# Another table of due times for the same instructions of a cross-attention and mixture-of-experts kernel

## The chip, the cores and the metric

The kernel runs on one core of one Trainium2 chip, as one launch of one program. A core has a matrix engine (TensorE, here PE, with its weight loads as PEld), three more compute engines (VectorE or DVE, ScalarE or ACT, GpSimd or POOL), and SyncE (SP), which issues transfers here. Each engine takes its instructions in the order in which they are written and waits at a semaphore until what it needs is there; the engines run beside each other. The 16 DMA engines carry the transfers between the chip's memory and the core's on-chip memories.

The metric is the time of one execution in microseconds (us), as the device measures it. Less is better.

## What is computed

There are 16 sequences of 256 tokens with 256 features in float32. Each has its own context of 77 rows. A normalised x attends to the context with 16 heads, the result is added to x with a gate, and a feed-forward block follows with two shared experts for every token and, for each token, the best 4 of 16 routed experts:

```python
def _L0_xattn_ref(query, key, value, ..., attn_mask, Wq, bq, Wk, bk, Wv, bv, Wo, bo):
    ...
    scores = jnp.einsum('bhtd,bhsd->bhts', q, k) * scale
    scores = scores + attn_mask[None, None, :, :]
    ...
    probs = jax.nn.softmax(scores, axis=-1)
    out = jnp.einsum('bhts,bhsd->bhtd', probs, v)
    ...
    return out @ Wo.T + bo

def _L0_ffn_ref(x, shared_up, shared_down, routed_up, routed_down, router_w):
    ...
    shared = jnp.einsum('tse,she->th', jax.nn.gelu(up_s, approximate=False), shared_down)
    probs = jax.nn.softmax(xt @ router_w.T, axis=-1)
    topk_p, topk_i = jax.lax.top_k(probs, TOP_K)
    ...
    return (shared + routed).reshape(b, s, h)
x = x + jnp.tanh(g_xattn[0]) * _L0_xattn_ref(_layernorm(x, axis=-1), ctx_1024, ctx_1024, ...)
x = x + jnp.tanh(g_ffn[0]) * _L0_ffn_ref(_layernorm(x, axis=-1), ...)
```

## The kernel before

**Tiling.** The 4096 tokens are eight groups of 512, each of two sequences and four tiles of 128 tokens. The groups 0 to 4 (tiles 0 to 19) are segment 0, the groups 5 to 7 (tiles 20 to 31) are segment 1. Each segment makes one list of its tokens by expert. The lists are cut into blocks of 128 rows, and two blocks are a pair: segment 0 has the pairs 0 to 47, segment 1 the pairs 48 to 79. A pair's two experts and row addresses are read from a table, so the instructions don't depend on which tokens went where.

**Steps.** All the work is cut into named steps, each on one engine, with an index of group, tile or pair in brackets.

- PE, attention: K and V (context), XT (transposes of x), Q, S (scores, four heads each), PT (transposes of the probabilities), PV (probabilities times values, one tile), OT and O (output of the heads, half a group). PE, experts: X2 (transposes of the rows after the second normalisation), R (router logits of a group), RK (line 1366; the ranks of the group's tokens within their experts), U and W (shared experts, up and down). PE, pairs: TURN (line 1378; transposes of a pair's rows), UP and DOWN.
- ACT: EXP (lines 733 to 737, the exponentials), copies out of PSUM, the GELU behind U and UP (lines 773 to 783), and the result of every even pair (line 785, DOWN).
- DVE: S and MAX (mask and maximum), LN1, LN2 and LN2B (normalisations), ROWS (line 883; the attention's residual, of one group, into the buffer x_res), GATE and IDX (top 4 and slots), TABLE, STAGE (line 1087; one pair's weights into place), the result of every odd pair (line 1102, DOWN), SUM (line 1112; one tile's five rows per token, four experts and one residual, added). ROWS(g) waits until an earlier X1 that used the same buffer has landed.
- POOL: RT1 and RT2 (line 1171, roots for the normalisations), SCAT (lines 1174 to 1179; four indirect transfers that scatter a tile's rows into the expert lists), SPREAD (lines 1183 to 1189; two indirect transfers that scatter a pair's result to its tokens).
- SP: transfers only. XIN and MASKIN (inputs), KB and VB (context blocks, 8 and 12 transfers each), X1 (lines 585 to 589; a group's residual rows out), TABLE1 (line 593), PADS (lines 596 to 602; 16 transfers that fill the ends of the lists), TABLE (line 607; the table back in), RIN (lines 609 to 629; a pair's rows in), FETCH (lines 631 to 644; a tile's five rows per token, 640 KB), STORE (lines 648 to 650; a tile out).

**Rings.** RIN(q) waits until SPREAD(q - 10) has landed, the taking of pair q's result until SPREAD(q - 4) has (line 785 and line 1102), FETCH(i) until STORE(i - 4) has. The first RIN of a segment waits for the table, for PADS and for all the scatters of the segment (line 609 on); the first FETCH of a segment waits for its last SPREADs.

**What sets the order.** Nothing is decided at run time. A planner's result is written into the kernel as a table, `DUE` (line 84), which gives each step of each engine a due time in units of 10 ns. Line 296 on sorts each engine's steps by it, and this sorted list is the order of that engine's instructions. `place_units` (line 311) then deals the eight PSUM banks to PE's steps in PE's order, each time the bank whose taker is due first. So a due time has effect only through the order (and the banks): an instruction runs when its engine has come to it and its semaphores are there, be that before or after the time written.

```python
    ORDER[_engine] = [(_step, _idx) for _, _, _step, _idx in sorted(_all)]
```

Of the kernel before, what the change touches and what calls it, by code (L numbers as in the profile page):

```python
# [1505 lines left out]
```

How the kernel before makes its waits and increments, by code:

```python
        def wait_full(eng, u):  # L487
            eng.wait_ge(bank_full[BANK[u]], USE[u] + 1)
# [1 line left out]
        def wait_free(eng, u):  # L491
            eng.wait_ge(bank_free[BANK[u]], USE[u] + 1)
# [1 line left out]
        def wait_spread(eng, q):  # L495
            eng.wait_ge(y_out[q % XG], 32 * (q // XG + 1))
# [1 line left out]
        def wait_taken(eng, q):  # L499
            eng.wait_ge(y_act if q % 2 == TAKES_Y["ACT"] else y_dve, q // 2 + 1)
# [22 lines left out]
            def load_x(n):  # L524
                if n:
                    sp.wait_ge(xn_ready, TILES * n)
                    sp.wait_ge(xr_ready, n)
                sp.dma_start(x_in[:, :, :], x_v[n]).then_inc(x_loaded, 16)
# [1 line left out]
            def load_mask(n):  # L530
                if n:
                    sp.wait_ge(mask_neg, n)
                sp.dma_start(mask_u[:, :], mask_v[n:n + 1, :].to_broadcast([P, BPG * S])).then_inc(mask_loaded, 16)
# [12 lines left out]
            def key_blocks(b):  # L546
                r = b % 2
                if b < 2:
                    sp.wait_ge(k_zeroed, 1)
                    for m in range(C):
                        wait_free(sp, ("K", (0, m)))
                else:
                    wait_full(sp, ("S", ((b - 2) // BPG, 2 * (b % BPG) + 1, QN - 1)))
                    for j in range(len(KW)):
                        if b * S < sum(KW[:j + 1]) and (b + 1) * S > sum(KW[:j]):
                            sp.wait_ge(k_stored[j], 16)
                for h8 in range(HPC):
                    rows = slice(D * h8, D * h8 + D)
                    if b < 2:
```

## Time and profile before

| | us |
|---|---|
| median of 3 runs | 654.62 |
| lowest, highest | 652.6, 658.06 |
| the profiled execution | 655.7 |
| its span in the trace | 653.9 |
| PE busy in the span | 552.7 (85%) |
| DVE, ACT, POOL busy | 401.4, 388.1, 312.3 |
| TensorE's mean granted clock, share of full speed | 0.932 |
| bytes moved by DMA | 106.58 MB, mean 163 GB/s |

The times are of whole executions; all views of the trace come from the one profiled execution and count from the start of its span. "Busy" leaves out issuing a transfer, waiting and branching. A matmul's row in a timeline begins where its engine began it and its end overlaps the next one, so what a unit costs is read from its start to the next start. In a timeline the transfers that SP issues stand at the time of issue, not of landing.

### The profile page before, as it was taken

How to read it: one execution, taken by the hardware profiler on the slowest of the kernel's cores; microseconds unless marked ns; L12 is line 12 of the kernel's file. 1: busy time of each engine (PE TensorE's matmuls, PEld its weight loads, DVE VectorE, ACT ScalarE, POOL GpSimd, SP SyncE). 2: the span in 40 equal slices, each digit the busy share in tenths (PEclk: the TensorE clock that was granted, in tenths of full speed). 3: DMA queues.
4: the chain of work that ended last, by engine and by line, in shares of the span. 5: the costliest groups of instructions: out<-in, count | busy, mean ns of one | idle time of the engine just before them, and what ended most of it. 6: DMA issues, size and time to landing. Idle time of an engine off the chain costs nothing.

```text
span 653.9 us, 11481 instructions
## 1 busy us (share of the span) xinstructions
PE 552.7 (85%) x3320; PEld 459.8 (70%) x3320; DVE 401.4 (61%) x1275; ACT 388.1 (59%) x1005; POOL 312.3 (48%) x319
## 2 busy tenths in 40 slices
...
GB/s 203 93 114 288 41 93 160 18 118 97 6 132 83 38 173 15 66 231 167 153 194 159 125 136 144 152 148 171 145 305 173 152 303 259 265 360 251 274 280 233
DMA packets 91717, 106.58 MB, mean 163 GB/s; under 512 B 43124, under 2 KB 77434, under 8 KB 90984
## 3 DMA queue, kind: packets, MB, share of 16 engines
...
## 4 chain that ended last, share of the span: by engine, by line
PE 58%; POOL 9%; DMA 9%; issue 9%; SPq 7%; DVE 5%; ACT 4%; DVEq 0%; POOLq 0%; ACTq 0%
PE bank L1216 40%; PE bank L1410 8%; POOL ys L1189 6%; DMA soft<-ys 4%; PE bank L1286 4%; SPq L574 3%; PE bank L1384 3%; DMA out_rows<-xn 2%; SPq L602 2%; POOL xs L1179 2%; ACT soft L737 1%; DMA ys<-x_res 1%; PE bank L1254 1%; PE bank L1331 1%; PE bank L1312 1%
## 5 line engine op out<-in xcount | busy, mean ns | idle before, releaser
L1189 POOL DMA_INDIRECT ys<-y_sb,early x160 | 161.8, 1011 | 68.7 <-issue 44.1
L1179 POOL DMA_INDIRECT xs<-xrow,slot x128 | 126.7, 990 | 83.0 <-DVE slot L1021 46.9
L737 ACT ACTIVATE soft<-soft,nmx 128x77 f32<-128x77 f32 x512 | 133.5, 353 | 10.4 <-DVE nmx L909 10.2
L1216 PE MATMUL bank<-x_t,w_up 128*128 128x128 f32 x640 | 89.7, 293 | 32.9 <-issue 23.1
L1216 PEld LDWEIGHTS bank<-x_t,w_up 128*128 128x128 f32 x640 | 84.9, 205 | 39.9 <-issue 38.1
L1171 POOL TENSOR_TENSOR rstd<-ve,neg_half 128x2 f32<-128x2 f32 (+1 forms) x24 | 21.1, 878 | 147.3 <-DVE ve L868 147.1
L1410 PE MATMUL bank<-w_ffn,hid 128*128 x320 | 85.1, 401 | 4.9 <-ACT hid L783 4.2
L1216 PEld LDWEIGHTS bank<-v_blk,soft 128*128 128x128 f32 x640 | 79.2, 193 | 6.2 <-issue 2.3
L1216 PE MATMUL bank<-v_blk,soft 128*128 128x136 f32 x640 | 81.1, 283 | 1.4 <-DMA v_blk<-v_scr 1.3
L1098 DVE COPY w_up<-w_ffn 128x256 f32 x160 | 43.3, 314 | 61.8 <-PE bank L1216 57.4
L1216 PE MATMUL bank<-k_blk,q_t 128*128 128x308 f32 x256 | 78.0, 428 | 1.0 <-ACT q_t L730 1.0
L1410 PEld LDWEIGHTS bank<-w_ffn,hid 128*128 128x128 f32 x320 | 58.6, 199 | 17.5 <-issue 11.0
L901 DVE SCALAR_TENSOR_TENSOR soft<-bank,am_b 128x308 f32<-128x308 f32 x128 | 57.1, 472 | 12.6 <-PE bank L1216 11.9
L783 ACT ACTIVATE hid<-bank 128x256 f32<-128x256 f32 x80 | 30.4, 384 | 56.6 <-PE bank L1216 56.3
L791 ACT ACTIVATE y_sb<-bank,early 128x256 f32<-128x256 f32 x80 | 33.6, 473 | 47.8 <-DMA ys<-y_sb,early 28.5
L744 ACT ACTIVATE soft<-bank 128x512 f32<-128x512 f32 (+1 forms) x96 | 46.5, 525 | 19.8 <-PE bank L1286 16.9
L1108 DVE TENSOR_SCALAR y_sb<-bank,early 128x256 f32<-128x256 f32 x80 | 35.0, 479 | 37.8 <-PE bank L1410 22.1
L778 ACT ACTIVATE x_t<-bank 128x512 f32<-128x512 f32 x80 | 45.0, 598 | 16.6 <-PE bank L1384 13.0
L1216 PEld LDWEIGHTS bank<-k_blk,q_t 128*128 128x128 f32 x256 | 44.6, 192 | 12.0 <-issue 2.3
L909 DVE TENSOR_REDUCE nmx<-soft 128x8 f32<-128x616 f32 x64 | 50.1, 790 | 3.4
L1286 PE MATMUL bank<-ident,soft 128*128 128x128 f32 x320 | 46.5, 276 | 3.2 <-ACT soft L737 3.2
L1286 PEld LDWEIGHTS bank<-ident,soft 128*128 128x128 f32 x320 | 38.0, 142 | 12.6 <-ACT soft L737 5.4
...
## 6 DMA issues: line engine op xcount, KB each, us to landing
early<-xs SPq DMA_DIRECT2D x160, 129.0 KB, 3.0
...
xs<-in_pad SPq DMA_DIRECT2D x34, 129.0 KB
...
ys<-y_sb,early POOLq DMA_INDIRECT x160
```

The lines of the kernel that those rows point to most:

```text
L737: last = nc.scalar.activation(s, s, ACT.Exp, bias=nmx[:, t % 2, HPC * c + h:HPC * c + h + 1])
L744: nc.scalar.activation(p_t[:, t % 2, 4 * i:4 * i + k, :].rearrange("p k n -> p (k n)"), bank(u)[:, 0:k * P], ACT.Copy).then_inc(bank_free[ ...
L778: nc.scalar.activation(x_t[:, q % 2, :], bank(u)[:, :], ACT.Copy).then_inc(bank_free[BANK[u]], 1)
L901: nc.vector.scalar_tensor_tensor(out=scr[:, t % 2, c, o:o + QW].rearrange("p (h s) -> p h s", h=QH), in0=bank(u)[:, 0:QW].rearrange("p (h ...
L909: nc.vector.tensor_reduce(nmx[:, t % 2, HPC * c:HPC * c + HPC], scr[:, t % 2, c, 0:HALF].rearrange("p (h s) -> p h s", h=HPC), X, ALU.max, ...
L1098: last = nc.vector.tensor_copy(w_up[:, q % 2, b, :], w_ffn[:, bass.ds(e, 1), 0:2 * P].rearrange("p a n -> p (a n)"))
L1108: last = nc.vector.tensor_scalar(y_sb[:, q % YR, b, :], bank(u)[:, b * E:(b + 1) * E], xg[:, q % XG, b, E + 1:E + 2], None, ALU.mult)
L1179: nc.gpsimd.indirect_dma_start(xs[s][:, :], bass.IndirectOffsetOnAxis(ap=slot[:, n % 2, t, k:k + 1], axis=0), xrow[:, n % 2, t, k, :], Non ...
L1189: nc.gpsimd.indirect_dma_start(ys[s][:, :], bass.IndirectOffsetOnAxis(ap=xg[:, q % XG, b, E:E + 1].bitcast(U32), axis=0), y_sb[:, q % YR, ...
L1216: mm = nc.tensor.matmul(dst, lhs, rhs, start=k == 0, stop=k == len(pairs) - 1)
L1286: mm = nc.tensor.transpose(bank(u)[:, (k - 4 * i) * P:(k - 4 * i + 1) * P], scr[:, t % 2, k // HCH, (k % HCH) * P:(k % HCH + 1) * P], iden ...
L1410: mm = nc.tensor.matmul(bank(u)[:, b * E:(b + 1) * E], hid[:, q % 2, b * P:(b + 1) * P], w_ffn[:, bass.ds(e, 1), 2 * P:4 * P].rearrange("p ...
```

## The change

Only the numbers in `DUE` change. No instruction is added, taken away or altered, each step stays on its engine, and the rings and waits are the same. Since the due times sort the steps, each engine's instructions stand in another order, and the PSUM banks are dealt anew. In the few words that come with the change: steps behind a group's attention are due half a tile sooner, shared experts half a tile later, and pairs from tile 23.

The core of the diff, with the first line of each step's times (the step's index grows from left to right):

```diff
--- before.py
+++ after.py
@@ -83,195 +83,195 @@
...
     "PE": {
...
-        "R": (7177, 11684, 16542, 20617, 24752, 28541, 36170, 43296,),
+        "R": (7177, 11618, 16558, 20355, 24289, 29456, 37195, 43937,),
-        "RK": (7833, 12487, 17412, 21487, 25622, 29432, 38161, 44452,),
+        "RK": (7834, 12296, 17428, 21140, 25048, 31088, 38124, 44971,),
-        "U": (7357, 7529, 11864, 12271, 16722, 16894, 20797, 20969, 24932, 25104, 28721, 29216, 37243, 37901, 43707,
+        "U": (7489, 7879, 11798, 12124, 16911, 17083, 20623, 20795, 24469, 24876, 30359, 31500, 37946, 38602, 44301,
...
-        "W": (8224, 8658, 12620, 13400, 17457, 17803, 21532, 21878, 25667, 26013, 31559, 32044, 38408, 39264, 44959,
+        "W": (9307, 9480, 13692, 13865, 17925, 18098, 21745, 22153, 25225, 26005, 33412, 34099, 40879, 41188, 45291,
...
-        "TURN": (29128, 29172, 29705, 29749, 30337, 30381, 31250, 32000, 32661, 32705, 33021, 33583, 34352, 34396,
+        "TURN": (28224, 28595, 28639, 29368, 29412, 30183, 30227, 30905, 31044, 31412, 31456, 32484, 32715, 33302,
...
     "DVE": {
...
-        "ROWS": (1246, 2743, 9455, 14431, 18807, 22879, 28067, 32688,),
+        "ROWS": (1246, 2743, 10180, 14582, 18798, 22853, 27353, 34962,),
-        "TABLE": (26033, 44875,),
+        "TABLE": (25478, 45411,),
-        "SUM": (52361, 52668, 52885, 53102, 54491, 54708, 55015, 55170, 56480, 57019, 57236, 57453, 58280, 58597,
+        "SUM": (50985, 51226, 51703, 51920, 52682, 53105, 53322, 54007, 54545, 54987, 55305, 55866, 56466, 57170,
...
     "POOL": {
...
-        "RT2": (5218, 6618, 8682, 11062, 13336, 15964, 17498, 19909, 21576, 24010, 25689, 27995, 32676, 35385, 39518,
+        "RT2": (5218, 6618, 8716, 11031, 13702, 15822, 17475, 19801, 23038, 23731, 26424, 28139, 30719, 36397, 41334,
...
-        "SCAT": (8174, 8772, 9280, 9788, 12828, 13426, 13934, 14442, 17758, 18266, 18774, 19282, 21836, 22344, 22852,
+        "SCAT": (8208, 8806, 9314, 9822, 12686, 13194, 13792, 14300, 17769, 18277, 18785, 19293, 21514, 22022, 22530,
...
-        "SPREAD": (30390, 30644, 31406, 31660, 31914, 32168, 32422, 33274, 33528, 33782, 34544, 34798, 35121, 36004,
+        "SPREAD": (29508, 30145, 30399, 30809, 31063, 31317, 32079, 32333, 32587, 32841, 33095, 33857, 34111, 34873,
...
     "SP": {
...
-        "XIN": (50, 2166, 3091, 9593, 14569, 18945, 23017, 28988,),
+        "XIN": (50, 2166, 3091, 10738, 14972, 19312, 23411, 29094,),
-        "KB": (1074, 1620, 2250, 4222, 6342, 9089, 10942, 13831, 14746, 18056, 19496, 22153, 23593, 24960, 28181,
+        "KB": (1074, 1620, 2250, 4222, 6342, 8743, 10942, 13485, 14636, 16761, 19354, 21773, 23453, 24291, 29136,
...
-        "VB": (3172, 3676, 4936, 5838, 7205, 10234, 12299, 15082, 16149, 18992, 20321, 23089, 24456, 27593, 29903,
+        "VB": (3172, 3676, 4936, 5838, 7205, 10234, 12604, 15014, 16257, 18808, 20191, 22907, 24904, 27246, 29472,
...
-        "X1": (8945, 13687, 18392, 22489, 27551, 32331, 39552, 46393,),
+        "X1": (9767, 14215, 18385, 22440, 26996, 34445, 41475, 46929,),
-        "MASKIN": (0, 1032, 5482, 9425, 14167, 18434, 22531, 25296,),
+        "MASKIN": (0, 1032, 5482, 9177, 14137, 17097, 22109, 27038,),
-        "TABLE1": (26501, 45343,),
+        "TABLE1": (25946, 45879,),
-        "TABLE": (28097, 46637,),
+        "TABLE": (27162, 47095,),
-        "PADS": (26543, 45385,),
+        "PADS": (25988, 45921,),
-        "RIN": (28517, 28786, 28887, 29030, 29131, 29231, 29332, 29433, 29534, 29803, 30812, 31066, 31828, 32082,
+        "RIN": (27750, 28019, 28120, 28221, 28322, 28422, 28523, 28624, 28725, 28994, 29976, 30567, 30821, 31231,
...
-        "FETCH": (51920, 51962, 52004, 52046, 53704, 53746, 53788, 53940, 55910, 56053, 56306, 56348, 57597, 57878,
+        "FETCH": (50528, 50570, 50612, 50654, 52009, 52295, 52337, 52988, 53709, 54125, 54265, 55025, 55609, 56207,
...
-        "STORE": (52524, 52894, 53048, 53561, 54654, 54895, 55826, 55868, 56742, 57182, 57399, 57639, 58443, 58760,
+        "STORE": (51148, 51389, 51866, 52253, 52845, 53268, 53667, 54170, 54807, 55375, 55567, 56046, 56829, 57333,
...
```

Sorted, SP's queue around the first list reads as follows. Before: KB(13), MASKIN(7), TABLE1(0), PADS(0), X1(4), VB(13), TABLE(0), KB(14), RIN(0 to 2), XIN(7), RIN(3 to 9), VB(14), KB(15). After: KB(13), VB(12), TABLE1(0), PADS(0), X1(4), MASKIN(7), TABLE(0), VB(13), RIN(0 to 9), XIN(7), KB(14), VB(14). FETCH(0 to 3) stand behind RIN(61) before and behind RIN(57) after; 12 FETCHs stand ahead of RIN(79) before and 16 after, and in after FETCH(20 to 23) stand together behind STORE(19). On POOL's queue 33 SPREADs stand ahead of SCAT(7,0) before and 37 after, 40 and 42 ahead of SCAT(7,3).

## Rows read from the trace of the kernel before

**Rows 1.** Page, transfers: count, KB each, median us from issue to landing

```profile
early<-xs SPq DMA_DIRECT2D x160, 129.0 KB, 3.0
```

**Rows 2.** Windows: us, busy (count) per engine, granted clock, DMA share, GB/s

```profile
250.00:275.00 25.00, 25.00 (x140) 19.46 (x139) 20.41 (x88) 17.36 (x44) 9.27 (x10) 1.00 0.30 45
275.00:300.00 25.00, 19.12 (x100) 15.38 (x98) 13.05 (x33) 16.39 (x55) 7.58 (x9) 0.86 0.70 160
...
525.00:550.00 25.00, 13.81 (x83) 12.42 (x84) 11.13 (x30) 8.35 (x19) 13.93 (x15) 0.73 0.80 265
550.00:575.00 25.00, 21.92 (x141) 19.41 (x140) 14.08 (x39) 10.62 (x25) 17.93 (x17) 0.93 0.86 293
575.00:600.00 25.00, 20.08 (x131) 18.02 (x130) 14.91 (x40) 11.26 (x25) 19.36 (x19) 0.91 1.00 360
```

**Rows 3.** Timeline, PE: start, us, engine, line, operation, count; Q(6,0), then RK(4)

```profile
258.84 1.88 PE L1216 MATMUL bank<-xq_t,w_qo 128*128 128x512 f32 x4
260.56 0.33 PE L1374 MATMUL bank<-r_sel,tri 128*128 128x64 f32 x2
```

**Rows 4.** Timeline, SP: TABLE1(0), PADS(0), X1(4), KB(14), RIN(0 to 2)

```profile
268.56 0.38 SPq L593 DMA_DIRECT2D tab_d<-tab_b  x1
270.69 16.04 SPq L602 DMA_DIRECT2D xs<-in_pad  x16
286.83 0.53 SPq L589 DMA_DIRECT2D ys<-x_res  x1
...
294.05 3.60 SPq L563 DMA_DIRECT2D k_blk<-k_scr  x8
299.39 2.57 SPq L629 DMA_DIRECT2D early<-xs  x5
```

**Rows 5.** Timeline, DVE: ROWS(6); in brackets the idle before it, and its releaser

```profile
293.05 1.23 DVE L892 TENSOR_TENSOR x_res<-x_in,bo_b 128x1024 f32<-128x1024 f32 x1 [4.23 <-DMA ys<-x_res]
```

**Rows 6.** Timeline, PE: X2(5,1), the first of seven units, and TURN(0) behind them

```profile
294.74 0.69 PE L1331 MATMUL bank<-ident,xrow 128*128 128x128 f32 x4 [3.61 <-DVE xrow L942]
...
304.21 1.04 PE L1384 MATMUL bank<-ident,early 128*128 128x128 f32 x8
```

**Rows 7.** Timeline, PE: UP, TURN and RK(7)

```profile
450.44 1.05 PE L1216 MATMUL bank<-x_t,w_up 128*128 128x128 f32 x8
451.33 0.60 PE L1384 MATMUL bank<-ident,early 128*128 128x128 f32 x4
451.76 0.33 PE L1374 MATMUL bank<-r_sel,tri 128*128 128x64 f32 x2
```

**Rows 8.** Timeline, POOL: SCAT(7,0), SPREAD(33), SPREAD(40), second half of SPREAD(79)

```profile
455.01 0.96 POOL L1179 DMA_INDIRECT xs<-xrow,slot  x1 [0.93 <-DVE slot L1021]
...
460.08 0.99 POOL L1189 DMA_INDIRECT ys<-y_sb,early  x1 [0.30 <-issue]
...
493.46 0.99 POOL L1189 DMA_INDIRECT ys<-y_sb,early  x1 [0.30 <-issue]
...
610.58 1.21 POOL L1189 DMA_INDIRECT ys<-y_sb,early  x1 [0.30 <-issue]
```

**Rows 9.** Timeline, DVE: SUM(0) with its wait, SUM(20)

```profile
534.15 0.69 DVE L1116 TENSOR_TENSOR soft<-soft 128x512 f32<-128x512 f32 x1 [10.87 <-DMA soft<-ys]
...
619.81 0.69 DVE L1116 TENSOR_TENSOR soft<-soft 128x512 f32<-128x512 f32 x1 [0.38 <-DMA soft<-ys]
```

**Rows 10.** Timeline, SP: FETCH(0 to 3), FETCH(20), FETCH(24), FETCH(31)

```profile
527.20 1.85 SPq L644 DMA_DIRECT2D soft<-ys  x4
...
615.25 0.32 SPq L644 DMA_DIRECT2D soft<-ys  x1
...
625.90 0.32 SPq L644 DMA_DIRECT2D soft<-ys  x1
...
645.07 0.32 SPq L644 DMA_DIRECT2D soft<-ys  x1
```

**Rows 11.** Lines by form, ACT: count, busy us, mean ns, idle before

```profile
L737 ACT ACT_TABLE_LOAD x12 | 15.4, 1283 | 0.2
```

More of the change, by code:

```diff
@@ L85 @@
     "PE": {
[37 rows of a table removed]
-        "TURN": (29128, 29172, 29705, 29749, 30337, 30381, 31250, 32000, 32661, 32705, 33021, 33583, 34352, 34396,
[11 rows of a table removed]
-        "DOWN": (29793, 30058, 30686, 30781, 31060, 31155, 31732, 32566, 33109, 33374, 33679, 33970, 34877, 35756,
[5 rows of a table removed]
[37 rows of a table added]
+        "TURN": (28224, 28595, 28639, 29368, 29412, 30183, 30227, 30905, 31044, 31412, 31456, 32484, 32715, 33302,
[11 rows of a table added]
+        "DOWN": (28919, 29809, 29904, 30531, 30626, 30949, 31133, 31845, 31940, 32389, 32528, 32803, 33163, 33912,
[5 rows of a table added]
     },
     "ACT": {
-        "K": (864, 1004, 3124, 3184, 4508, 9644,),
@@ L164 @@
-        "X2": (5576, 6995, 9704, 11582, 14186, 16451, 18541, 20556, 22197, 24657, 26809, 28483, 33096, 36084, 40400,
-            43064,),
-        "REXP": (7445, 12109, 16928, 21006, 25107, 28860, 36810, 43562,),
-        "U": (7557, 7745, 12129, 12471, 16948, 17136, 21026, 21214, 25327, 25515, 28921, 29537, 37443, 38212, 43928,
-            44079,),
-        "TURN": (29437, 29487, 29805, 29855, 30635, 30685, 31322, 32088, 32733, 32783, 33186, 33656, 34451, 34919,
[11 rows of a table removed]
-        "DOWN": (30333, 30835, 31183, 31855, 33402, 33802, 35019, 35990, 37108, 37590, 38983, 40256, 41398, 42047,
-            42726, 43232, 44344, 44895, 45786, 46160, 46884, 47438, 48386, 49402, 50080, 50454, 51942, 52316, 53061,
-            53431, 53805, 54359, 55127, 55681, 56185, 56689, 57412, 57782, 58156, 58710,),
+        "K": (864, 1004, 3124, 3184, 4508, 9512,),
@@ new lines @@
+        "XT": (1221, 1271, 3521, 3771, 7515, 7565, 12263, 12313, 16600, 16650, 20383, 20937, 25165, 25265, 30608,
+            30658,),
+        "Q": (1611, 1784, 4221, 4679, 8252, 8469, 12777, 13149, 17456, 17674, 21563, 21673, 25814, 25989, 31996,
+            33191,),
+        "EXP": (2019, 2347, 2547, 2874, 3321, 3571, 3821, 4021, 5626, 5826, 6203, 6403, 7045, 7245, 8770, 9312,
[13 rows of a table added]
+        "COPY": (5412, 6831, 9098, 11387, 13930, 16105, 17835, 20094, 23251, 24067, 26596, 28346, 30902, 36599,
+            41541, 43687,),
@@ new lines @@
+        "X2": (5576, 6995, 9262, 11551, 14294, 16500, 17999, 20258, 23415, 24231, 26760, 28978, 32837, 36763, 41705,
+            43851,),
+        "REXP": (7445, 11910, 16927, 20667, 24649, 29808, 37529, 44203,),
+        "U": (7689, 8079, 11998, 12363, 17111, 17299, 20987, 21175, 24869, 25076, 30708, 31936, 39692, 39792, 44559,
+            44717,),
+        "TURN": (28296, 28878, 28928, 29708, 29758, 30508, 30558, 31106, 31156, 31836, 31886, 32556, 32787, 33430,
[11 rows of a table added]
+        "DOWN": (29406, 30206, 30768, 31534, 32233, 32651, 33286, 34395, 35137, 36465, 37727, 39330, 39952, 40524,
+            41939, 42658, 43459, 43901, 44907, 45587, 46834, 47296, 47800, 49265, 49964, 50338, 50892, 51865, 52317,
+            52871, 53588, 53962, 54707, 55255, 55820, 56255, 57016, 57605, 58201, 58670,),
```

55 lines of the change are left out of this document (24 added, 31 removed), and 220 rows, old and new, of the table DUE.

## The prediction

> **What bounds the kernel now.** I read the windows by stage first, then each queue's timeline where a stage changes hands. Three stages show, with a different limit in each. In the attention stage TensorE (PE) is the limit: it is busy 25.00 of 25.00 us from 250 to 275 us [rows 2]. There the order of the steps moves work between times and saves nothing by itself. Between 525 and 600 us PE has holes and the DMA share climbs from 0.80 to 1.00 [rows 2]; the limit passes between GpSimd's scattering (POOL), the take of a pair's result and the transfers. After the last scatter at 610.58 [rows 8] only the sums of token tiles remain: fetch, add, store, through a ring of four buffers, to the end of the span at 653.9.
>
> What sets the end is therefore the last SPREAD, and before it two hand-overs: the list of segment 0 to its first pair, and the last router of segment 1 (RK(7)) to POOL's SCAT(7,0), behind which POOL is nearly gapless. I follow the change along these points. The sum is made against the profiled execution: span 653.9, time 655.7, so 1.8 us outside the span. The median of the runs shown is 654.62, 1.1 lower than the profiled one; I carry the difference over to the median.
>
> **The first list.** Sorting both tables by due time shows seven PE units that stood ahead of RK(4) and now stand behind it: XT(6,0), XT(6,1), OT(5,0), PT(5,2,0), PT(5,2,1), O(5,0), Q(6,0). A unit of four transposes takes 0.43 us (451.33 to 451.76 [rows 7]), Q takes 1.72 (258.84 to 260.56 [rows 3]), and O has as many columns to stream. 5 x 0.43 + 2 x 1.72 = 5.6 us. PE is the limit there, so RK(4) goes from 260.56 to about 254.9, and what hangs on it, the ranks and TABLE1(0) on SP's queue, from 268.56 [rows 4] to about 263.0.
>
> From TABLE1(0) to RIN(0) SP took 299.39 - 268.56 = 30.83 us [rows 4], of which PADS(0) alone 16.04. The order of after takes KB(14) (3.60 [rows 4]) out of this stretch, puts VB(13) behind TABLE(0), where it is still ahead of RIN(0), and adds MASKIN(7), one issue, about 0.5 as X1(4)'s. 30.83 - 3.60 + 0.5 = 27.7, so RIN(0) is issued at 290.7 instead of 299.39. It lands 3.0 us after its issue [rows 1], plus about 0.6 for the issue itself: TURN(0) at 294.3 instead of 304.21 [rows 6]. The cover: VectorE (DVE) sits in ROWS(6), which waits for X1(4) to land. X1(4) is issued at 286.83 [rows 4] and DVE resumes at 293.05 [rows 5], 6.2 us later. In after ROWS(6) stands ahead of MAX(6,1,1) and STAGE(0), so these wait with it; X1(4) goes out at 286.83 - 5.6 = 281.2, DVE resumes at 287.4, and the maximum and the exponentials behind it are through at about 291.5, just before TURN(0). If that cover is gone, the 4.23 us that DVE idled there [rows 5] are added: 298.5.
>
> **To the last router.** The seven units X2(5,1), S(6,3,2), S(6,3,3), PT(6,2,0), R(5), U(5,0), PV(6,1), which ran between 294.74 and 304.21 [rows 6], now stand behind TURN(0). That is 9.47 us of PE at a granted clock of 0.86 [rows 2], 8.1 at full clock; I take 8.1, with 9.5 as the other bound. Ahead of RK(7) the new order also puts three TURN, four UP and four DOWN of the pairs 33 to 37. TURN is 0.43 and UP 0.89 (450.44 to 451.33 [rows 7]); DOWN has the columns of UP: 3 x 0.43 + 8 x 0.89 = 8.4. Nothing leaves. From TURN(0) to RK(7) before: 451.76 - 304.21 = 147.55 [rows 6, 7]. After: 294.3 + 147.55 + 8.1 + 8.4 = 458.35, so the last router comes 6.6 us later than before. The early start is thus spent on getting four more pairs done ahead of it.
>
> **POOL from there.** SCAT(7,0) began 455.01 - 451.76 = 3.25 us behind RK(7) [rows 7, 8]; after: 461.6. One SCAT takes 460.08 - 455.01 = 5.07 us, one SPREAD two transfers of 0.99 + 0.30, so 2.58 [rows 8]. Before, 33 SPREADs stood ahead of SCAT(7,0) and 40 ahead of the end of SCAT(7,3); by these prices it should end at 455.01 + 4 x 5.07 + 7 x 2.58 = 493.35, and the next SPREAD begins at 493.46 [rows 8]. In after's order 37 and 42 stand ahead: 461.6 + 20.28 + 5 x 2.58 = 494.8. From there to the last SPREAD's end 38 remain instead of 40. Before: 610.58 + 1.21 = 611.79, less 493.46, is 118.33 us, of which 40 x 2.58 = 103.2 and 15.1 idle. Part of the idle is paid by DVE's stop at SUM(0), 10.87 us [rows 9]: FETCH(0) stood behind RIN(61) and was issued at 527.20 [rows 10]. After puts FETCH(0 to 3) behind RIN(57) and SUM(0) behind DOWN(51) instead of DOWN(53). Both then hang on SPREAD(47), and the wait is a transfer's 534.15 - 527.20 = 6.95 [rows 9, 10] plus about 1.4 for RIN(57) ahead of it: 8.4, so 2.5 less. After: 494.8 + 98.0 + 12.6 = 605.4.
>
> **The tail.** Before: 653.9 - 611.8 = 42.1 us. Sixteen FETCHs instead of twelve stand ahead of RIN(79), and FETCH(20 to 23) go out together. Before, FETCH(20) to FETCH(24) took 625.90 - 615.25 = 10.65, a fetch landing at its sum 4.56 later, and FETCH(31) went out 29.82 behind FETCH(20) [rows 9, 10]. If the four land one after the other, the first round costs no more than before and the last fetch gains about 2; if they land together, after 7 to 9, the round takes about 15 and loses 4. The new order also has three stores ahead of FETCH(24). I take +1.0: 43.1.
>
> 605.4 + 43.1 = 648.5, against 653.9: -5.4. The median follows: 654.62 - 5.4 = 649.2.
>
> **What costs nothing.** DVE's copies, POOL's RT2 and SP's KB, VB and XIN move within stretches where their own queue has slack; W and U later on PE only exchange places with attention work while PE is full. The change regroups ScalarE's (ACT) activations: its order changes function 32 times instead of the 30 table loads in the trace, of which I show the exponential's, 1283 ns each [rows 11]. Two more are 2.6 us on an engine with slack; if ACT had none at that place, they would delay one pair by 1.3 us each. The Trainium skill, "ScalarE: Activation LUTs", section "What ACT_TABLE_LOAD costs", adds a drain to each load; by that rule the two would cost 5.3 us (an estimate from that page). The trace has only 0.2 us of idle before all twelve exponential loads together [rows 11], so it does not show the drain.
>
> **The rivals.**
> A, the forecast: between -3 and -9, as the bounds on TURN(0), on the seven units and on the tail combine. 0.40.
> B, more gain: half of POOL's remaining 12.6 us of idle goes too, since fetches and sums no longer stand in front of takes, and the tail's bound of -2 holds instead of +1: 649.2 - 6.3 - 1 to 3, about 640 to 642. For it: 37 instead of 33 SPREADs are done early, so PE can stay ahead. Against: the idle is also due to transfers. 0.18.
> C, no change: TURN(0) comes early but heads PE's in-order queue while its rows are late behind PADS(0), X1(4) and ROWS(6). With 298.5 for TURN(0) (+4.2) and the four pairs sooner costing their full 8.4, only 1.2 is left: 653.4. 0.22.
> D, slower: transfers become the bound. The three windows from 525 to 600 moved 25 x (265 + 293 + 360) = 22.95 MB [rows 2]. After, four more tiles of 640 + 128 KB (3.1 MB) fall into the pair stretch, FETCH(0 to 3) with as much leave it ahead, and it is to be some 5 us shorter: 22.95 MB in 70 us is 328 GB/s. The rows show 265 to 360, 306 in the mean. At 304 (22.95 MB in 75.4 us) the gain is gone; at 285, between the mean and the first window, it takes 80.5 us, 10.5 more than 70: 649.2 + 10.5 = 659.7; at 265 it takes 86.6: 665.8. I put it at 662, the middle. For it: the share is already 1.00 in one window. Against: that same window moved 360. 0.20.
>
> **How the numbers follow.** About 1% (6.5 us) is what a measurement of this kernel can tell from no change. Half of A (0.20) and B (0.18) lie below 648.1: faster 0.38. The other half of A and C: same 0.42. D: slower 0.20. The range takes A and C whole, B down to 641, and D up to 662, which leaves out half of D and half of B, just under 0.2. The likeliest case alone spans 645.6 to 651.6.
>
> **What the profile after would show.** RK(4) near 255, RIN(0) near 291 and TURN(0) near 294 say the first part is right; DVE idle on X1(4)'s transfer followed by a PE hole at TURN(0) says C. RK(7) near 458, SCAT(7,0) near 462, the 43rd SPREAD near 495 test the middle. DVE's wait at SUM(0) near 8 us and the last SPREAD near 605 test the third part; windows from 515 to 605 at share 1.00 with POOL idle longer than 13 us in all say D. A last SPREAD to end of 38 to 47 us tests the tail. The forecast is wrong if the pairs 33 to 37 are not ready ahead of RK(7), so that PE waits there instead of working.

## The result and the profile after

The changed kernel took 647.62 us (median of 646.37 to 650.48) against 654.33 us for the kernel before on the same chip: the ratio is 0.9872, with a 95% interval from 0.9832 to 0.9911. That is 1.3% faster. The forecast was 649.2 with a range from 641 to 662. The profiled execution has a span of 646.7 us, 7.2 less than before.

The sum of the forecast came out, but its terms did not. The windows of the profile after (columns as in [rows 2]) show where the time went:

```profile
275.00:300.00 25.00, 16.92 (x101) 14.49 (x100) 12.67 (x33) 12.21 (x43) 6.49 (x7) 0.86 0.75 201
...
375.00:400.00 25.00, 21.33 (x133) 18.06 (x131) 14.43 (x59) 17.83 (x39) 14.05 (x15) 0.93 0.43 129
...
525.00:550.00 25.00, 22.68 (x162) 20.45 (x161) 16.45 (x43) 11.88 (x28) 19.31 (x19) 1.00 0.99 343
550.00:575.00 25.00, 21.48 (x148) 18.98 (x147) 18.00 (x47) 12.91 (x29) 19.19 (x20) 1.00 1.03 376
575.00:600.00 25.00, 22.43 (x150) 19.55 (x149) 17.41 (x46) 11.56 (x27) 19.15 (x19) 1.00 0.98 356
```

Between 275 and 300 us PE is busy for less time than before, 16.92 us instead of 19.12 [rows 2]. Between 525 and 600, where before three windows carried 265, 293 and 360 GB/s with POOL at 13.93, 17.93 and 19.36 us, all three now carry 343 to 376 GB/s and POOL is busy 19.2 us in each. With its 0.30 us between two transfers that is all the time POOL has. PE, which ran at a granted clock of 0.73 to 0.93 there, is granted 1.00 throughout. So the stretch that the forecast left nearly as it was has lost its idle time, and the first pairs, which were to start 9.9 us earlier, start 4.8 earlier in this pair of profiles (TURN(0) at 299.4 instead of 304.2).

The points at which the stages hand over follow. The timeline of PE after, with X2(6,1) and RK(7):

```profile
383.33 0.67 PE L1331 MATMUL bank<-ident,xrow 128*128 128x128 f32 x4 [3.67 <-DVE xrow L942]
...
468.96 0.33 PE L1374 MATMUL bank<-r_sel,tri 128*128 128x64 f32 x2
```

The timeline of POOL after, with SCAT(7,0), the first SPREAD behind SCAT(7,3) and the second half of the last SPREAD:

```profile
473.77 1.09 POOL L1179 DMA_INDIRECT xs<-xrow,slot  x1 [0.30 <-issue]
...
507.17 0.99 POOL L1189 DMA_INDIRECT ys<-y_sb,early  x1 [0.30 <-issue]
...
607.76 0.98 POOL L1189 DMA_INDIRECT ys<-y_sb,early  x1 [0.30 <-issue]
```

The timeline of DVE after, with SUM(0):

```profile
530.38 0.69 DVE L1116 TENSOR_TENSOR soft<-soft 128x512 f32<-128x512 f32 x1 [1.77 <-DMA soft<-ys]
```

The timeline of SP after, with FETCH(0 to 3), FETCH(20 to 23), FETCH(24 and 25) and FETCH(31):

```profile
525.48 1.78 SPq L644 DMA_DIRECT2D soft<-ys  x4
...
610.13 1.96 SPq L644 DMA_DIRECT2D soft<-ys  x4
...
619.22 0.94 SPq L644 DMA_DIRECT2D soft<-ys  x2
...
637.34 0.32 SPq L644 DMA_DIRECT2D soft<-ys  x1
```

RK(7) comes at 468.96 instead of 451.76 [rows 7], 17.2 us later where 6.6 was forecast. (The profile of before is the earliest of its kind. By the table below RK(7) is at 456.2 in the mean of the six kernels with the early order and the X1(4) of before, and at 468.2 in the five with those of after: 12 us later.) From the first SPREAD behind SCAT(7,3) to the end of the last one POOL needs 608.74 - 507.17 = 101.6 us for 38 SPREADs, 38 x 2.58 = 98.0 and 3.5 over; before, 40 SPREADs took 118.3 [rows 8] with 15.1 over. The tail is 646.7 - 608.74 = 38.0 us instead of 42.1. Added up against before, with the SPREAD at 2.58: the last scatter of segment 1 is 13.7 later, two SPREADs fewer behind it give 5.2, the lost idle time gives 11.6, the tail gives 4.1. That is -7.2.

### The profile page after: what moved, and what is told of

It reads as the page before. It is cut to its first block, busy times and chain, and to the rows that moved or that the text cites. A ratio compares the mean times of both kernels' runs of the same rounds, so it can differ in the third digit from the quotient of the medians.

```text
span 646.7 us, 11483 instructions
## 1 busy us (share of the span) xinstructions
PE 544.8 (84%) x3320; PEld 453.5 (70%) x3320; DVE 399.8 (62%) x1275; ACT 389.1 (60%) x1007; POOL 312.5 (48%) x319
## 4 chain that ended last, share of the span: by engine, by line
PE 32%; POOL 25%; issue 11%; DMA 11%; SPq 8%; DVE 8%; ACT 4%; DVEq 0%; POOLq 0%; ACTq 0%
PE bank L1216 25%; POOL ys L1189 18%; POOL xs L1179 6%; DMA soft<-ys 4%; SPq L574 4%; PE bank L1286 3%; ACT soft L737 2%; SPq L602 2%; DMA ys<-x_res 2%; DMA x_in<-in_x 2%; PE bank L1410 1%; DMA ys<-y_sb,early 1%; SPq L563 1%; DMA early<-in_ctxT 1%; POOL rstd L1171 1%
## 5 line engine op out<-in xcount | busy, mean ns | idle before, releaser
L1189 POOL DMA_INDIRECT ys<-y_sb,early x160 | 163.0, 1019 | 77.4 <-issue 45.4
L737 ACT ACTIVATE soft<-soft,nmx 128x77 f32<-128x77 f32 x512 | 133.3, 350 | 37.4 <-DVE nmx L909 37.2
L1216 PE MATMUL bank<-x_t,w_up 128*128 128x128 f32 x640 | 85.1, 282 | 11.4 <-ACT x_t L778 4.9
L1216 PEld LDWEIGHTS bank<-x_t,w_up 128*128 128x128 f32 x640 | 81.3, 197 | 17.0 <-issue 14.9
L1216 PE MATMUL bank<-v_blk,soft 128*128 128x136 f32 x640 | 79.5, 280 | 1.3 <-DMA v_blk<-v_scr 1.0
L1410 PEld LDWEIGHTS bank<-w_ffn,hid 128*128 128x128 f32 x320 | 56.8, 193 | 18.4 <-issue 12.7
L1216 PEld LDWEIGHTS bank<-k_blk,q_t 128*128 128x128 f32 x256 | 46.1, 196 | 12.5 <-issue 2.9
L1384 PE MATMUL bank<-ident,early 128*128 128x128 f32 x320 | 44.9, 276 | 9.1 <-DMA early<-xs 9.1
```

The source lines that it names most:

```text
L737: last = nc.scalar.activation(s, s, ACT.Exp, bias=nmx[:, t % 2, HPC * c + h:HPC * c + h + 1])
L1189: nc.gpsimd.indirect_dma_start(ys[s][:, :], bass.IndirectOffsetOnAxis(ap=xg[:, q % XG, b, E:E + 1].bitcast(U32), axis=0), y_sb[:, q % YR, ...
L1216: mm = nc.tensor.matmul(dst, lhs, rhs, start=k == 0, stop=k == len(pairs) - 1)
L1384: mm = nc.tensor.transpose(bank(u)[:, (C * b + c) * P:(C * b + c + 1) * P], xg[:, r, b, c * P:(c + 1) * P], ident[:, :])
L1410: mm = nc.tensor.matmul(bank(u)[:, b * E:(b + 1) * E], hid[:, q % 2, b * P:(b + 1) * P], w_ffn[:, bass.ds(e, 1), 2 * P:4 * P].rearrange("p ...
```

## The experiments

The table gives for each kernel the ratio of its time to the kernel before, timed on the same chip beside it, and from its profiled execution the points of the hand-overs (us from the start of the span). "Idle" is POOL's idle time between SCAT(7,3) and the last SPREAD beyond the 0.31 us that lies between any two of its transfers (some transfers hold POOL longer than the usual 0.98, which the 3.5 and 15.1 above count too); "last" is the end of the last SPREAD.

| kernel | ratio (95%) | TURN(0) | RK(7) | end of SCAT(7,3) | idle | last | tail |
|---|---|---|---|---|---|---|---|
| before | 1 | 304.2 | 451.8 | 493.2 | 11.9 | 611.8 | 42.1 |
| after | 0.987 (0.983 to 0.991) | 299.4 | 469.0 | 506.9 | 0.4 | 608.7 | 38.0 |
| after_again | 0.983 (0.974 to 0.991) | 297.0 | 466.6 | 504.5 | 1.9 | 606.5 | 38.1 |
| early_sums_undone | 1.018 (1.013 to 1.023) | 300.1 | 470.2 | 508.1 | 18.6 | 626.2 | 44.1 |
| after_then_before | 1.011 (1.002 to 1.020) | 300.0 | 467.0 | 504.9 | 7.7 | 613.8 | 45.7 |
| before_then_after | 0.980 (0.972 to 0.988) | 308.3 | 455.9 | 497.3 | 2.7 | 606.7 | 38.6 |
| late_in_before | 0.993 (0.989 to 0.996) | 309.3 | 456.6 | 497.8 | 10.9 | 614.5 | 37.0 |
| sums_in_before | 0.984 (0.979 to 0.990) | 306.7 | 455.4 | 496.6 | 3.1 | 607.5 | 37.2 |
| four_early | 0.997 (0.989 to 1.005) | 311.3 | 459.0 | 500.3 | 2.9 | 609.3 | 43.4 |
| x1_first | 0.981 (0.976 to 0.986) | 296.8 | 467.4 | 505.4 | 0.4 | 608.0 | 36.1 |
| x1_first_in_before | 0.999 (0.995 to 1.002) | 304.9 | 454.7 | 496.0 | 8.8 | 611.0 | 44.8 |
| x1_xin6 | 0.979 (0.970 to 0.987) | 297.0 | 466.8 | 504.8 | 2.0 | 607.7 | 38.2 |
| ring6 | 0.997 (0.991 to 1.003) | 299.0 | 468.4 | 506.3 | 0.0 | 606.9 | 45.4 |
| ring6_seam | 0.991 (0.985 to 0.996) | 310.4 | 458.5 | 499.7 | 0.3 | 606.7 | 43.8 |

**The places of the fetches and sums, taken back and put in alone.** The first pair of kernels moves only FETCH and STORE on SP and SUM on DVE. Anchored at RIN and DOWN, they get the places that they have in the other kernel.

```diff
--- before.py
+++ late_in_before.py
-        "SUM": (52361, 52668, 52885, 53102, 54491, 54708, 55015, 55170, 56480, 57019, 57236, 57453, 58280, 58597,
+        "SUM": (50682, 50692, 52047, 52057, 53267, 53720, 53730, 54411, 54873, 55412, 55422, 55786, 56290, 56877,
...
-        "FETCH": (51920, 51962, 52004, 52046, 53704, 53746, 53788, 53940, 55910, 56053, 56306, 56348, 57597, 57878,
+        "FETCH": (50828, 50838, 50848, 50858, 51829, 53110, 53120, 53470, 53859, 54804, 54824, 55275, 55645, 56215,
...
--- after.py
+++ early_sums_undone.py
-        "SUM": (50985, 51226, 51703, 51920, 52682, 53105, 53322, 54007, 54545, 54987, 55305, 55866, 56466, 57170,
+        "SUM": (51391, 52085, 52095, 52105, 53693, 53703, 54172, 54182, 56263, 56761, 56771, 56781, 57894, 57904,
...
-        "FETCH": (50528, 50570, 50612, 50654, 52009, 52295, 52337, 52988, 53709, 54125, 54265, 55025, 55609, 56207,
+        "FETCH": (51918, 51928, 51938, 51948, 53475, 53485, 53495, 53576, 55697, 55955, 56116, 56126, 57397, 57417,
...
```

> The kernel before, with only FETCH and STORE on SP and SUM on DVE moved to the places among RIN and DOWN that they have in the changed kernel (FETCH(0 to 3) behind RIN(57), SUM(0) behind DOWN(51), 16 FETCHs ahead of RIN(79)). Theory 1, the places of the fetches and sums took POOL's idle time away: SCAT(7,3) still ends near 493, the 40 SPREADs behind it take 103 plus about 4 idle instead of 15, last SPREAD near 600.5, tail 38 instead of 42: span near 638.5, time near 640, faster than the changed kernel. Theory 2, POOL's idle went because more pairs were done ahead of the last router: the idle stays near 12 to 15, only the tail gains, time near 650.

> The changed kernel, with only FETCH, STORE and SUM put back to the places among RIN and DOWN that they had before. Theory 1: SCAT(7,3) ends near 507 as in the changed kernel, then 38 SPREADs take 98 plus 15 idle, last SPREAD near 620, tail 42: time near 664, slower than before. Theory 2: idle stays near 4, last SPREAD near 609, tail 42, time near 652.

With its new places taken out, the changed kernel takes 670.23 us against 658.45 before, a ratio of 1.018. POOL's idle is back, its largest piece right behind the first fetches. The timeline of DVE of early_sums_undone, SUM(0):

```profile
542.79 0.69 DVE L1116 TENSOR_TENSOR soft<-soft 128x512 f32<-128x512 f32 x1 [6.77 <-DMA soft<-ys]
```

The timeline of POOL of the same kernel:

```profile
550.96 1.18 POOL L1189 DMA_INDIRECT ys<-y_sb,early  x1 [8.85 <-DVE y_sb L1108]
```

The timeline of PE of the same kernel, UP behind STAGE(56):

```profile
545.95 2.05 PE L1216 MATMUL bank<-x_t,w_up 128*128 128x128 f32 x8 [7.31 <-DVE w_up L1098]
```

DVE stands 6.77 us at SUM(0), takes no pair's result and copies no weights meanwhile, PE stands 7.31 us for these weights, and POOL, which has used up the results in the ring of four, stands 8.85 us. That speaks for theory 1, but the run makes the price too high by a fault of its own. Placed by its DOWN alone, SUM(0) stands ahead of STAGE(56) here, while it stood behind it in the kernel before. The clean reverse is after_then_before below, with every step behind the seam in its old order: 1.011, and 7.7 us of idle instead of 18.6. Put alone into the kernel before, the same places gave only 0.9925, and the idle stayed at 10.9. The timeline of PE of late_in_before shows why:

```profile
588.59 2.04 PE L1216 MATMUL bank<-x_t,w_up 128*128 128x128 f32 x8 [4.41 <-DVE w_up L1098]
```

The timeline of POOL of the same kernel, behind it:

```profile
593.73 0.98 POOL L1189 DMA_INDIRECT ys<-y_sb,early  x1 [6.70 <-ACT y_sb L791]
```

PE waits 4.41 us for a pair's weights (STAGE), which DVE copies only behind two SUMs that wait for their fetch, and POOL misses a result for 6.70 us. A SUM placed by its DOWN alone had come ahead of a STAGE here too. So both runs tested the places of the sums with the same fault, and better ones followed.

**The seam.** The second pair takes the order of one kernel on all engines up to about TURN(49), and the order of the other from there. Its diff renumbers every step behind the seam; of FETCH the first line is:

```diff
--- before.py
+++ before_then_after.py
-        "FETCH": (51920, 51962, 52004, 52046, 53704, 53746, 53788, 53940, 55910, 56053, 56306, 56348, 57597, 57878,
+        "FETCH": (50825, 50867, 50909, 50951, 52306, 52592, 52634, 53285, 54006, 54422, 54562, 55322, 55906, 56504,
...
--- after.py
+++ after_then_before.py
-        "FETCH": (50528, 50570, 50612, 50654, 52009, 52295, 52337, 52988, 53709, 54125, 54265, 55025, 55609, 56207,
+        "FETCH": (52052, 52094, 52136, 52178, 53836, 53878, 53920, 54072, 56042, 56185, 56438, 56480, 57729, 58010,
...
```

> Every engine follows the order of the kernel before up to about TURN(49), RIN(51) and SPREAD(43), and from there the order of the changed kernel for all the steps that are left, with the steps of PE, ACT, DVE, POOL and SP kept together. Theory 1, the order of the pair stretch alone takes POOL's idle away: 40 SPREADs behind SCAT(7,3) with about 4 us idle, tail 38, time near 0.978 of the kernel before, better than the changed kernel. Theory 2, the pair stretch can only be run without idle because 37 instead of 33 pairs are done ahead of the last router: POOL keeps 10 us or more of idle, time near 0.993 of before, as in the run with the fetches and sums alone.

> The reverse: the order of the changed kernel up to about TURN(49), RIN(53) and SPREAD(45), and from there the order of the kernel before. Theory 1: POOL idles 13 to 20 us in the pair stretch, tail 42, time near 1.018 of before, as in the run with the fetches and sums put back. Theory 2: time near 0.995 of before.

> The changed kernel once more, unaltered, on the same chip as the three others, to compare with directly: 0.987 of the kernel before, POOL idle under 5 us from SCAT(7,0) to the last SPREAD, RK(7) near 469.

On one chip: 644.94 us with the old order first and the new one behind, 646.79 for the changed kernel, 664.26 with the new order first and the old one behind; the table has their ratios to the kernel before. The late half alone gives all of the gain; the early half alone costs 1.1%, and with the new late half it costs nothing that can be measured (0.980 and 0.983, with intervals that overlap). Of after_then_before the time agrees with theory 1 (1.018 lies in its interval, 0.995 of theory 2 does not), but the idle of 13 to 20 us that theory 1 gave did not come: it is 7.7, and a long tail, 45.7, has its part in the loss. The table shows why the early half is neutral there: it brings SCAT(7,3) to its end some 7 us later but leaves two SPREADs fewer (5.2 us) behind it.

**Sums at their full places, and the first four fetches alone.**

```diff
--- before.py
+++ sums_in_before.py
-        "SUM": (52361, 52668, 52885, 53102, 54491, 54708, 55015, 55170, 56480, 57019, 57236, 57453, 58280, 58597,
+        "SUM": (50774, 50866, 52139, 52616, 53267, 53720, 53730, 54411, 55335, 55504, 55596, 56100, 56967, 57401,
...
--- before.py
+++ four_early.py
-        "FETCH": (51920, 51962, 52004, 52046, 53704, 53746, 53788, 53940, 55910, 56053, 56306, 56348, 57597, 57878,
+        "FETCH": (50828, 50838, 50848, 50858, 53704, 53746, 53788, 53940, 55910, 56053, 56306, 56348, 57597, 57878,
...
```

(In sums_in_before FETCH and STORE are those of late_in_before.)

> The kernel before with FETCH, STORE and SUM at the places of the changed kernel once more, but now each SUM stands behind the same DOWN and the same STAGE as there, not behind the DOWN alone. Theory 1a, the places of the fetches and sums are all of the gain, and the first such run missed half of it because its SUMs stood ahead of STAGEs (PE waited 4.41 us for a pair's weights at 588.6): POOL's idle falls from 13 to 5 us or less, time near 0.98 of before. Theory 2a, the rest of the pair stretch's order is needed as well: time stays near 0.9925.

> The kernel before with FETCH(0 to 3) alone moved from behind RIN(61) to behind RIN(57); SUM(0) keeps its place behind DOWN(53). Theory 6, the one long stop of DVE at SUM(0) (10.87 us) is what POOL's ring of four results cannot cover: the stop falls to 4 to 6 us, POOL's idle of 4.67 and 2.74 us behind it goes, time 0.99 of before or a little less. Rival: the idle is made up of all the later fetches as well and the next stop takes its place: within 2 us of before.

With each SUM behind the right STAGE too, the ratio is 0.984 and POOL's idle 3.1: the places of three steps, FETCH, STORE and SUM, bring the kernel before to the time of the changed one. With the first four fetches alone DVE no longer waits at SUM(0), and the profile shows most of the idle gone (2.9, and 109.0 us for 40 SPREADs instead of 118.6), but the tail stays at 43.4, and the time (0.997, from 0.989 to 1.005) does not settle whether the gain of 1% that was expected is there. The idle of single profiles scatters as well: the three kernels with all fetches and sums in the places of before show 11.9, 8.8 and 7.7. Theory 6 is thus borne out by that one trace and left open by the times.

What changed in DVE's waiting is its shape more than its sum. The waits of DVE between 515 and 612 us (engine, line that waited, releaser: us in total, times, longest), in the kernel before:

```profile
DVE soft L1116 <- DMA soft<-ys: 13.0, 3, 10.9
```

The same waits in the changed kernel:

```profile
DVE soft L1116 <- DMA soft<-ys: 11.3, 12, 1.8
```

13.0 us in three waits, one of 10.9, have become 11.3 us in twelve, none above 1.8. What a stop costs POOL shows where it ends. The timeline of POOL in the kernel before, its first SPREAD behind SUM(0)'s stop:

```profile
536.83 0.98 POOL L1189 DMA_INDIRECT ys<-y_sb,early  x1 [4.67 <-DVE y_sb L1108]
```

DVE stopped at 523.28 and POOL had work until 532.16, that is 8.88 us; the ring's four results last 4 x 2.58 = 10.3 at most. From SUM(0) at 534.15 to this SPREAD it is 2.68 us. So the stop of 10.87 cost POOL 10.87 + 2.68 - 8.88 = 4.67. In early_sums_undone a shorter stop cost more, 6.77 + 8.17 - 6.09 = 8.85, since POOL had less in store and the way to the next result led through STAGE, UP and DOWN. The twelve short waits are not what it takes: sums_in_before, as fast as the changed kernel, has three waits of 7.4 in all there. The timeline of DVE of sums_in_before, SUM(0):

```profile
526.75 0.69 DVE L1116 TENSOR_TENSOR soft<-soft 128x512 f32<-128x512 f32 x1 [6.17 <-DMA soft<-ys]
```

The timeline of POOL of the same kernel, behind it:

```profile
531.73 0.98 POOL L1189 DMA_INDIRECT ys<-y_sb,early  x1 [1.13 <-DVE y_sb L1108]
```

There POOL had work for 10.0 us from the start of the stop, and a stop of 6.17 cost it 1.13.

**The first hand-over.** Here the forecast had named X1(4), ROWS(6) and the hole on PE. The timeline of SP of the changed kernel, from X1(4) to RIN(0) and on:

```profile
281.23 0.83 SPq L589 DMA_DIRECT2D ys<-x_res  x1
282.11 0.81 SPq L533 DMA_DIRECT2D mask_u<-in_mask  x1
282.97 0.68 SPq L607 DMA_DIRECT2D tab_row<-tab_d  x1
283.75 8.18 SPq L574 DMA_DIRECT2D v_blk<-v_scr  x12
293.67 8.58 SPq L629 DMA_DIRECT2D early<-xs  x16
```

The timeline of DVE of the changed kernel, ROWS(6):

```profile
291.99 1.23 DVE L892 TENSOR_TENSOR x_res<-x_in,bo_b 128x1024 f32<-128x1024 f32 x1 [11.09 <-DMA ys<-x_res]
```

The timeline of PE of the changed kernel, transposes of probabilities ahead of TURN(0):

```profile
296.12 1.54 PE L1286 MATMUL bank<-ident,soft 128*128 128x128 f32 x6 [8.08 <-ACT soft L737]
```

X1(4) lands 10.8 us after its issue, not 6.2 as before [rows 4, 5], DVE stands 11.09 us and PE 8.08. So I sent X1(4) ahead of PADS(0):

```diff
--- after.py
+++ x1_first.py
-        "X1": (9767, 14215, 18385, 22440, 26996, 34445, 41475, 46929,),
+        "X1": (9767, 14215, 18385, 22440, 25967, 34445, 41475, 46929,),
--- before.py
+++ x1_first_in_before.py
-        "X1": (8945, 13687, 18392, 22489, 27551, 32331, 39552, 46393,),
+        "X1": (8945, 13687, 18392, 22489, 26522, 32331, 39552, 46393,),
--- after.py
+++ x1_xin6.py
-        "XIN": (50, 2166, 3091, 10738, 14972, 19312, 23411, 29094,),
+        "XIN": (50, 2166, 3091, 10738, 14972, 19312, 22906, 29094,),
...
-        "X1": (9767, 14215, 18385, 22440, 26996, 34445, 41475, 46929,),
+        "X1": (9767, 14215, 18385, 22440, 25967, 34445, 41475, 46929,),
```

> The changed kernel with one due time altered: X1(4) goes out ahead of PADS(0) instead of behind it. Theory 3, the hole of 8.08 us on PE near 288 to 296 comes from ROWS(6), which waits 11.09 us for X1(4) to land: X1(4) lands near 276, PADS(0) starts some 2 us later, the hole shrinks to under 3 us, RIN(0) comes 1.5 to 2 later, RK(7) some 5 us earlier than 468.9, and with it the end: time near 643. Theory 4, PE would stand at TURN(0) anyway, whose rows come with RIN(0): PE's idle only moves to TURN(0), RK(7) and the end stay within 1.5 us or get 2 later.

> The kernel before with one due time altered: X1(4) goes out ahead of PADS(0). Theory 3: DVE's idle of 4.23 us at ROWS(6) and PE's of 3.61 at X2(5,1) go, RK(7) comes 3 us earlier, time near 651.5. Theory 4: no change beyond 1 us, as the router of group 7 hangs on PADS(0) and RIN(0), which come 1 us later.

> The changed kernel with two due times altered: X1(4) ahead of PADS(0), and XIN(6) ahead of VB(11). Theory 5, PE's loss of some 3 us ahead of RK(4) comes from XIN(6), which goes out 5.8 us later than before (behind VB(11), 240.59 instead of 234.79): RK(4) comes 3 us earlier, near 254, and with X1(4) RK(7) near 464; POOL has no idle behind it, so the end comes as much earlier: time 4 to 5 below the changed kernel on the same chip. Rival: only X1(4) counts, 1.5 to 2 below the changed kernel.

In x1_first ROWS(6) no longer waits (it runs at 280.35). But the timeline of DVE of that kernel, MAX(6,1,1) and STAGE(0), reads:

```profile
281.48 0.79 DVE L909 TENSOR_REDUCE nmx<-soft 128x8 f32<-128x616 f32 x1
292.38 0.49 DVE L1098 COPY w_up<-w_ffn 128x256 f32 x2 [10.12 <-issue]
```

The timeline of PE of that kernel has the hole still:

```profile
293.32 0.69 PE L1286 MATMUL bank<-ident,soft 128*128 128x128 f32 x2 [5.24 <-DVE soft L901]
```

The timeline of SP of that kernel, TABLE(0), issued right behind the 16 transfers of PADS(0):

```profile
285.92 0.68 SPq L607 DMA_DIRECT2D tab_row<-tab_d  x1
```

DVE stands 10.12 us again, one step on: by the code STAGE(0) waits for the table, and the table comes in behind PADS(0). PE's hole falls only from 8.08 to 5.24, and RK(7) stays at 467.4, among the 466.6 to 470.2 of the kernels without the move. By the time alone theory 3 would not fall: the 643 us that it gave are 0.983 of 654.33, and 0.981 was measured. It falls by RK(7), which was to come 5 us earlier. XIN(6) ahead of VB(11) adds nothing that can be measured: RK(4) at 256.9 beside 255.8 in after_again, where theory 5 has 254; RK(7) at 466.8 beside 466.6; 0.979 beside 0.983 on that chip, with intervals that overlap. In the kernel before, the same move of X1(4) gives 0.999. Theories 3 and 5 fall: DVE's wait for X1(4) was real, but another stood right behind it for the same 16 transfers.

**The tail.**

```diff
--- after.py
+++ ring6.py
-XG, YR, CR = 10, 4, 4
+XG, YR, CR = 10, 4, 6
...
-        y_c = soft[:, 0:CR * YROWS * E].rearrange("p (r k e) -> p r k e", r=CR, k=YROWS)
-        o_c = xn
+        y_more = v_blk[:, :, :, :, :].rearrange("p a c h w -> p (a c h w)")
+        y_c = [soft[:, r * YROWS * E:(r + 1) * YROWS * E].rearrange("p (k e) -> p k e", k=YROWS) for r in range(4)] + \
+            [y_more[:, r * YROWS * E:(r + 1) * YROWS * E].rearrange("p (k e) -> p k e", k=YROWS) for r in range(CR - 4)]
+        o_c = [xn[:, r, :] for r in range(4)] + [o_n[:, r, :] for r in range(CR - 4)]
...
```

> The changed kernel with six buffers instead of four between FETCH and STORE (two more in memory that attention has left) and, in the tail, FETCH(20 to 25) together and then STORE(k), FETCH(k + 6). Theory 7, the tail is a chain through the ring (three rounds of about 9 us from FETCH(20) to FETCH(31)): SUM(31) comes 27 to 30 us behind FETCH(20) instead of 32.7, tail 33 to 35 instead of 38, time 3 to 5 us below the changed kernel. Rival, the transfers are the limit in the tail: within 1.5 us of the changed kernel.

> The same ring of six in the kernel that follows the order of before up to TURN(49) and that of the changed kernel from there. By theories 1 and 7 together: 3 to 5 us below that kernel, near 0.973 of before. By the rival of the tail: near 0.98 of before.

Both came out 6 to 9 us slower than the kernels that they were made from (0.997 against 0.983 to 0.987, 0.991 against 0.980), all of it in the tail. SP's timeline of ring6 (L652 is STORE, L646 FETCH) shows that the edit did not test what it was made for:

```profile
621.76 0.43 SPq L652 DMA_DIRECT2D out_rows<-xn  x1
625.65 0.32 SPq L646 DMA_DIRECT2D soft<-ys  x1
626.01 0.43 SPq L652 DMA_DIRECT2D out_rows<-o_n  x1
630.04 0.32 SPq L646 DMA_DIRECT2D v_blk<-ys  x1
```

I had placed FETCH(k + 6) right behind STORE(k), and it waits for just that store to land. The next STORE stands behind it, ready or not. So the tail became one chain of a store's landing (3.9 to 4.0 us) and a fetch's issue per tile, 4.4 us each. Before and after the change at least one other store lies between a store and the fetch that waits for it. Whether a ring of six in a better order shortens the tail is open.

## Why the prediction was right, step by step

**RK(4) and the first list.** The five and a half microseconds for seven units became 2.5 (RK(4) at 258.1 in the profile after, 255.8 to 259.2 in the other kernels with the new early order). The forecast had PE full up to there. The windows of the kernel before, then after:

```profile
150.00:175.00 25.00, 24.95 (x162) 20.62 (x161) 18.64 (x64) 23.34 (x73) 5.63 (x6) 1.00 0.22 53
```

```profile
150.00:175.00 25.00, 23.30 (x163) 20.37 (x162) 19.92 (x55) 22.75 (x76) 4.56 (x5) 1.00 0.22 55
```

In the new order PE has holes there: 1.65 us less of work in this window, 3.6 less from the start to 258 us (244.7 instead of 248.3). What opens them was not tested, except that XIN(6) does not. From TABLE1(0) to RIN(0) the forecast held (27.4 us, 27.7 forecast), so RIN(0) came at 293.67 instead of 290.7, and TURN(0) at 299.4, close to the 298.5 that the forecast gave for the cover being gone. Over the profiles with X1(4) in its place, TURN(0) came 9.3 us earlier with the new early order (five at 297.0 to 300.1, mean 299.1, against six at 304.2 to 311.3, mean 308.4). That is near the 9.9 of the forecast, but the forecast counted from the one profile at 304.2, the earliest of its kind.

**To the last router.** This term was mis-sized. Forecast were 8.1 + 8.4 = 16.5 us more from TURN(0) to RK(7); the profile shows 468.96 - 299.4 = 169.6 instead of 147.55, 22 more. The windows from TURN(0) to RK(7), before, then after:

```profile
304.21:451.76 147.55, 141.54 (x926) 122.19 (x925) 81.53 (x285) 108.84 (x244) 100.02 (x101) 1.00 0.52 160
```

```profile
299.36:468.96 169.60, 159.01 (x1038) 137.57 (x1037) 90.62 (x324) 124.80 (x280) 106.06 (x108) 0.99 0.49 150
```

The work was priced nearly right: PE is busy 17.5 us longer. Its idle time, to which the forecast added nothing, grew from 6.0 to 10.6. The waits of PE in this stretch, columns as above, name it. Before:

```profile
PE bank L1331 <- DVE xrow L942: 0.3, 1, 0.3
```

After:

```profile
PE bank L1331 <- DVE xrow L942: 6.9, 3, 3.7
```

X2, now due sooner, waits 6.9 us for DVE's LN2B, which waits for a root from POOL. (The same three waits are 6.7 and 7.1 in early_sums_undone and after_again.) The step of the forecast that failed is the one that put RT2 among what costs nothing. That is read from the traces; no run moved RT2 back alone. The timeline of DVE after, LN2(6,1) and LN2B(6,1):

```profile
376.31 0.18 DVE L865 BATCH_NORM_AGGREGATE mv<-st 128x2 f32<-128x6 f32 x1
...
382.71 0.80 DVE L942 TENSOR_SCALAR xrow<-x_res,mv,rstd 128x256 f32<-128x256 f32 x2 [4.26 <-POOL rstd L1171]
```

The timeline of POOL after, SPREAD(14), the end of SPREAD(16) and RT2(6,1):

```profile
374.46 1.00 POOL L1189 DMA_INDIRECT ys<-y_sb,early  x1 [0.30 <-issue]
...
380.94 0.98 POOL L1189 DMA_INDIRECT ys<-y_sb,early  x1 [0.30 <-issue]
381.93 0.74 POOL L1171 TENSOR_TENSOR rstd<-ve,neg_half 128x2 f32<-128x2 f32 x1
```

The variance was there at 376.8; the root, 0.74 us of work, stood behind SPREADs (three of them from 374.46 on) until 381.93, and PE stood 3.67 at X2(6,1).

**POOL from SCAT(7,0).** SCAT(7,0) came 4.8 us behind RK(7) instead of 3.25, behind SPREADs without a gap. The counts held: 37 and 42 SPREADs, 38 left, SCAT(7,3) 33.4 us after the start of SCAT(7,0), as priced. The idle did not: 12.6 forecast, 3.5 measured. I had reckoned SUM(0)'s wait at 8.4 instead of 10.87; it was 1.77 in the changed kernel, because DVE came to it at 528.6 instead of 523.3 and the fetch took 4.9 us instead of 6.95 from issue to sum. And I had priced only that wait. Of POOL's other idle pieces before, two (2.35 us at 563.0 and 3.39 at 603.7) follow a stand of PE at UP of 2.79 and 3.62 us, and ahead of each ACT had waited for a free place in the ring of results (3.67 and 4.45). These went too; by which step is not shown. This was rival B's outcome (half of the idle goes), and it went further.

**The tail.** +1.0 was forecast, -4.1 came. The timeline of DVE after, SUM(20):

```profile
614.10 0.69 DVE L1116 TENSOR_TENSOR soft<-soft 128x512 f32<-128x512 f32 x1 [7.98 <-DMA soft<-ys]
```

Of the two bounds the lower one held: SUM(20) ran 4.0 us after its fetch's issue, not 7 to 9, and SUM(21) to SUM(23) followed without a wait. FETCH(20) went out 1.4 us after the last SPREAD instead of 3.5, and FETCH(31) 27.2 us behind it instead of 29.8. Over the kernels with the old tail order the tail is 42.1 to 45.7 us, with the new one 36.1 to 38.6.

**The rivals.** C's mechanism was at work at the first hand-over, with the sign that the forecast had named for it (DVE idle on X1(4), then a hole on PE, just ahead of TURN(0)), and did not decide. D did not come: the stretch from 525 to 600 needed 328 GB/s by the forecast and carried 343 to 376 (the share at 0.98 to 1.03). The rates of 265 and 293 before had been what a starved POOL asked for, not what the transfers could give. The Trainium skill, "DMA: Bandwidth & Descriptors", section "Where 436 GB/s comes from", gives about 358 GB/s for the memory's side and 435 for the fabric; of the three windows after the change, one (376) passes the first, and all stay below the second.

**The table loads.** Two more loads came, as counted (32 instead of 30). The profile after shows each at 1283 ns with 0.2 us or less of idle ahead of all of one line's together, but for the first one of the kernel; no price of them is seen in the time.

So the forecast came within 2 us by luck: a loss that it had too small (by 12.4 us at the end of SCAT(7,3), 10.6 of them at RK(7)) met two gains that it had too small or of the wrong sign (by 9.1 of idle and 5.1 in the tail). The direction was right, the mechanism in the main was not. The forecast had its gain in four pairs done ahead of the last router and took 2.5 us from the idle; in the runs the early order gives nothing, and the places of the fetches, stores and sums give all of it.
